# A fused first attention step, rows of x gathered during the sort, and places written in two stages

### What does this kernel compute?

```python
# L0, spline convolution: K = 5 knots a side
xk  = jnp.einsum('ni,kio->nko', x, W)
msg = sum(basis(edge_attr)[:, None] * xk[src, idx])     # four corners of the cell
agg = jax.ops.segment_max(msg, dst, num_segments=N)
...
# L1, per layer: scores, a softmax over the edges of one src, three steps of propagation
h = layernorm(x)
t = lambda W, att: jnp.einsum('mhd,hd->mh', jnp.tanh((h @ W).reshape(n, 2, 64)), att)
scores = leaky_relu(t(W_h, att_h)[src] + t(W_t, att_t)[dst] + s_r[edge_type])
m = segment_max(scores, src); e = jnp.exp(scores - m[src]); w = e / segment_sum(e, src)[src]
A = 0.85 * w
Z = h for both heads
for _ in range(3):
    Z = segment_sum(A[:, :, None] * Z[dst], src) + 0.15 * h
ent = Z.reshape(n, 128) @ W_o + x
```

### What does the change do?

Three parts. (1) The rows of x for spline layer 0 go into one tile for all 196 columns; 152 of its indirect gathers are issued in the sort's stage and 44 at the head of the spline stage. The basis tables are computed in the sort's stage. (2) Two of the place writes follow each group of scatters in spline layer 0 (98 of 196), and the rest stay behind the hidden rows. (3) Attention step 0 is computed inside the score stage, four columns at a time, with a running maximum and decaying sums; `join_peaks` rescales afterwards. The src and dst rows of every edge stay in the tile pair.

```diff
+IN_SORT = 152
...
-def sort_edges(nc, T, N, key_src, ...):
+def sort_edges(nc, A, E, T, N, key_src, ..., hatT, hat1, ahead):
+        basis = Basis(s, A, E, T, hatT, hat1, ident)
         @block.gpsimd
+            ahead.issue(pool, 0, IN_SORT)
         @block.tensor
+            basis.tensor(nc, pe)
         @block.scalar
+                if 3 <= n < 3 + basis.NB:
+                    basis.scalar(nc, act, n - 3)
         @block.vector
             dve.wait_ge(s_packed, 4)
+            basis.vector(nc, dve)
-def basis_tables(nc, A, E, T, hatT, hat1, ident):
+class Basis:
...
+    def vector(self, nc, dve):
...
+class Ahead:
+    def issue(self, pool, lo, hi):
+        nc = self.nc
+        last = pool.to_reg(self.N - 1)
+        for at in range(lo, hi):
+            nc.gpsimd.indirect_dma_start(
+                out=self.out[:, at, :], out_offset=None, in_=self.table[:, :],
+                in_offset=bass.IndirectOffsetOnAxis(ap=self.idx[:, at:at + 1], axis=0),
+                bounds_check=last, oob_is_err=False).then_inc(self.s_rows[at // self.BLOCK], 16)
+    def wait(self, eng, at):
+        eng.wait_ge(self.s_rows[at // self.BLOCK], 16 * self.BLOCK)
...
+            if ahead:
+                ahead.issue(pool, IN_SORT, T)
+                for g in range(NG):
+                    scatter(g)
+                    places.some(pool, WITH_SCATTER * g, WITH_SCATTER * (g + 1))
+            else:
...
-    def issue(self, pool):
-        nc, T = self.nc, self.T
+    def some(self, pool, lo, hi):
+        nc = self.nc
         last = pool.to_reg(self.N - 1)
-        for at in range(T):
+        for at in range(lo, hi):
             nc.gpsimd.indirect_dma_start(
                 out=self.table[:, :], out_offset=bass.IndirectOffsetOnAxis(ap=self.tabS["endrow"][:, at:at + 1], axis=0),
                 in_=self.tabS["pos1"][:, at:at + 1], in_offset=None, bounds_check=last,
                 oob_is_err=False).then_inc(self.s_placed, 16)
-        pool.wait_ge(self.s_placed, 16 * T)
+        self.done = hi
+    def issue(self, pool):
+        self.some(pool, self.done, self.T)
+        pool.wait_ge(self.s_placed, 16 * self.T)
...
-def attention_scores(nc, name, A, layer, T, N, HH, srcS, dstS, ident, srel, score, hdst, ptrS):
+def attention_scores(nc, name, A, layer, T, N, HH, srcS, dstS, ident, srel, score, pair, ptrS, tab, top, total, ends, EG):
+                if g >= RING:
+                    pool.wait_ge(s_xt, 2 * (g - RING + 1))
+                for at in range(g * GR, g * GR + GR):
+                    nc.gpsimd.indirect_dma_start(
+                        out=pair[:, at, 0:ROW], out_offset=None, in_=HH[:, :],
+                        in_offset=bass.IndirectOffsetOnAxis(ap=srcS[:, at:at + 1], axis=0),
+                        bounds_check=last, oob_is_err=False).then_inc(s_got[g % RING], 16)
...
+            for g in range(NG + 1):
+                if g < NG:
+                    pe.wait_ge(s_got[g % RING], 32 * GR * (g // RING + 1))
+                    if g >= 2:
+                        pe.wait_ge(s_xc, 2 * (g - 1))
+                    for t in range(GR):
+                        nc.tensor.transpose(psX[g % 2][:, t, 0, :], pair[:, g * GR + t, 0:D], ident[:, :])
+                        ins = nc.tensor.transpose(psX[g % 2][:, t, 1, :], pair[:, g * GR + t, ROW:ROW + D], ident[:, :])
+                        if t % 2:
+                            ins.then_inc(s_xt, 1)
+                if g:
+                    k = g - 1
+                    pe.wait_ge(s_xc, 2 * (k + 1))
+                    if k >= 2:
+                        pe.wait_ge(s_th, 2 * (k - 1))
+                    for t in range(GR):
                         for n in range(2):
+                            ins = nc.tensor.matmul(psS[k % 2][:, t, n * P:(n + 1) * P], xT[:, k % 2, t, n, :], w[:, n, :],
                                                    start=True, stop=True)
+                        if t % 2:
+                            ins.then_inc(s_mm, 1)
...
+            def exponents(k):
+                act.wait_ge(s_low, 3 * (k + 1))
+                if k >= 2:
+                    act.wait_ge(s_run, 2 * GR * (k - 1))
+                nc.scalar.activation(ex[:, k % 2, :, :, :], low[:, k % 2, :, :, :], ACT.Exp).then_inc(s_exp, 1)
+            def shares(k):
+                q = k % SHORT
+                act.wait_ge(s_inv, k + 1)
+                act.wait_ge(s_run, 2 * GR * (k + 1))
+                if k >= SHORT:
+                    act.wait_ge(s_kept[q], 16 * (k // SHORT))
+                for t in range(GR):
+                    for hd in range(2):
+                        nc.scalar.activation(share[:, q, t, hd * D:(hd + 1) * D], run[:, q, t, hd * D:(hd + 1) * D],
+                                             ACT.Copy, scale=inv[:, q, t, hd:hd + 1]).then_inc(s_share, 1)
+            for g in range(NG + 2):
+                if g < NG:
+                    for half in range(2):
+                        act.wait_ge(s_xt, 2 * g + half + 1)
+                        if g >= 2:
+                            act.wait_ge(s_mm, 2 * (g - 1))
+                        cut = slice(2 * half, 2 * half + 2)
+                        nc.scalar.activation(xT[:, g % 2, cut, :, :], psX[g % 2][:, cut, :, :], ACT.Copy).then_inc(s_xc, 1)
+                    if g >= 2:
+                        act.wait_ge(s_prod, g - 1)
+                    for half in range(2):
+                        act.wait_ge(s_mm, 2 * g + half + 1)
+                        nc.scalar.activation(th[:, g % 2, 2 * half:2 * half + 2, :], psS[g % 2][:, 2 * half:2 * half + 2, :],
+                                             ACT.Tanh).then_inc(s_th, 1)
+                if 1 <= g <= NG:
+                    exponents(g - 1)
+                if g >= 2:
+                    shares(g - 2)
...
+            def scores(g):
+                at = slice(g * GR, (g + 1) * GR)
+                dve.wait_ge(s_got[g % RING], 32 * GR * (g // RING + 1))
+                nc.vector.tensor_copy(ptrS[:, at], pair[:, at, ROW + D]).then_inc(s_ptr, 1)
+                dve.wait_ge(s_th, 2 * (g + 1))
+                if g:
+                    dve.wait_ge(s_four, g)
+                nc.vector.tensor_tensor(prod[:, :, :], th[:, g % 2, :, :],
+                                        bcast(att[:, :, :].rearrange("p n d -> p (n d)"), 1, GR), ALU.mult).then_inc(s_prod, 1)
+                dve.wait_ge(s_prod, g + 1)
+                st.wait()
+                nc.vector.tensor_reduce(s4[:, :, :], prod[:, :, :].rearrange("p g (q d) -> p g q d", d=D),
+                                        AX.X, ALU.add).then_inc(s_four, 1)
+                dve.wait_ge(s_four, g + 1)
+                st.link(nc.vector.tensor_tensor(s2[:, :, :], s4[:, :, 0:2], s4[:, :, 2:4], ALU.add))
+                st.link(nc.vector.tensor_tensor(s2[:, :, :], s2[:, :, :], srel[:, at, 2 * layer:2 * layer + 2], ALU.add))
+                st.link(nc.vector.scalar_tensor_tensor(score[:, at, :], s2[:, :, :], 0.01, s2[:, :, :], ALU.mult, ALU.max))
+                for hd in range(2):
+                    st.did(nc.vector.tensor_tensor_scan(top[:, g * GR + 1:g * GR + GR + 1, hd], tab["neg"][:, at],
+                                                        score[:, at, hd], top[:, g * GR, hd:hd + 1], ALU.add, ALU.max))
+                st.wait()
+                if g >= 2:
+                    dve.wait_ge(s_exp, g - 1)
+                peak = top[:, g * GR + 1:g * GR + GR + 1, :]
+                nc.vector.tensor_tensor(low[:, g % 2, 0, :, :], top[:, g * GR:g * GR + GR, :], peak,
+                                        ALU.subtract).then_inc(s_low, 1)
+                nc.vector.tensor_tensor(low[:, g % 2, 1, :, :], score[:, at, :], peak, ALU.subtract).then_inc(s_low, 1)
+                dve.wait_ge(s_low, 3 * g + 1)
+                nc.vector.tensor_scalar(low[:, g % 2, 0, :, :], low[:, g % 2, 0, :, :], 0.0, None, ALU.min).then_inc(s_low, 1)
+            def sums(k):
+                at, q = slice(k * GR, (k + 1) * GR), k % SHORT
+                dve.wait_ge(s_exp, k + 1)
+                if k:
+                    dve.wait_ge(s_run, 2 * GR * k)
+                for hd in range(2):
+                    st.did(nc.vector.tensor_tensor(term[:, :, hd * D:(hd + 1) * D], pair[:, at, ROW:ROW + D],
+                                                   bcast(ex[:, k % 2, 1, :, hd], 2, D), ALU.mult))
+                st.link(nc.vector.tensor_tensor(decay[:, :, :], ex[:, k % 2, 0, :, :], bcast(tab["keep"][:, at], 2, 2),
+                                                ALU.mult))
+                if k >= SHORT:
+                    dve.wait_ge(s_share, 2 * GR * (k - SHORT + 1))
+                for t in range(GR):
+                    m = k * GR + t
+                    if m:
+                        dve.wait_ge(s_run, 2 * m)
+                    prev = run[:, (m - 1) // GR % SHORT, (m - 1) % GR, :] if m else before[:, :]
+                    for hd in range(2):
```

(163 more changed lines are left out.)

215 lines of the change are left out of this document (114 added, 101 removed).

### Where does the old version spend its time?

One profiled execution on the slowest core, in us unless ns is written; L12 is line 12 of the kernel. 1 busy time (PEld: TensorE's weight loads), 2 busy tenths in 40 slices (PEclk: granted clock), 3 DMA queues, 4 the chain that ended last, 5 costly groups with the idle time before them and its releaser, 6 DMA issues. The chain is left out here.

```text
span 8182.7 us, 60050 instructions
## 1 busy us (share of the span) xinstructions
PE 2930.3 (36%) x12038; PEld 2003.5 (24%) x12038; DVE 3843.0 (47%) x11048; ACT 2782.9 (34%) x8873; POOL 4642.1 (57%) x4606
## 2 busy tenths in 40 slices
PE   0598349932553013233552012241000005687000
PEld 0344324432432012233441012241000004454000
DVE  7354325476225642255226542275342127577357
ACT  2355225556113432244215332252000007343036
POOL 0377677765773577713771777704777750675720
PEclk9899779865555555565555555565555557787555
DMA  3011501185111332264111422184231127221133
GB/s 136 20 37 36 199 20 37 37 192 141 25 24 45 96 78 47 47 200 143 24 24 64 92 67 48 44 271 142 44 50 37 35 68 214 52 49 33 49 132 130
DMA packets 597092, 660.58 MB, mean 81 GB/s; under 512 B 370160, under 2 KB 439058, under 8 KB 596764
## 3 DMA queue, kind: packets, MB, share of 16 engines
q1 hardware_dynamic: 451660, 501.94, 19.3%
q0 software_dynamic: 145104, 155.24, 10.7%
HBM read 363.35 MB, written 302.63 MB: 81 GB/s over the span
## 5 line engine op out<-in xcount | busy, mean ns | idle before, releaser
L1954 POOL DMA_INDIRECT step_rows<-EG,ptrS x784 | 795.1, 1014 | 248.2 <-issue 197.0
L696 PE MATMUL spline_psV<-spline_Wr,spline_scaled 128*128 128x320 f32 (+1 forms) x2352 | 827.5, 480 | 0.0
L2010 ACT ACTIVATE step_share<-step_run,rz 128x64 f32<-128x64 f32 x2352 | 591.9, 335 | 451.4 <-DVE step_run L2052 451.4
L719 ACT ACTIVATE spline_tmp<-spline_psV,hat 128x64 f32<-128x64 f32 x1960 | 421.9, 337 | 447.9 <-PE spline_psV L696 447.9
L2036 DVE SCALAR_TENSOR_TENSOR step_rows<-hdst,step_rows 128x256 f32<-128x256 f32 x392 | 149.3, 423 | 896.1 <-DMA step_rows<-EG,ptrS 896.1
L2240 DVE SCALAR_TENSOR_TENSOR deg_run<-deg_run,tabD_keep,deg_rows 128x64 f32<-128x64 f32 x585 | 167.8, 287 | 681.9 <-DMA deg_rows<-EG,ptrD 507.3
L696 PEld LDWEIGHTS spline_psV<-spline_Wr,spline_scaled 128*128 128x128 f32 (+1 forms) x2352 | 397.2, 195 | 362.3 <-issue 240.1
L557 POOL DMA_INDIRECT att_rs<-HH,att_islot x392 | 402.8, 1027 | 142.8 <-issue 120.4
L557 POOL DMA_INDIRECT att_rd<-HH,att_islot x392 | 401.1, 1023 | 133.0 <-issue 110.9
L653 POOL DMA_INDIRECT byD<-spline_run,tabD_endown x392 | 391.6, 999 | 138.6 <-issue 113.0
L2185 POOL DMA_INDIRECT deg_rows<-EG,ptrD x392 | 399.3, 1019 | 123.9 <-issue 118.9
(11 more groups left out here) (632 smaller groups left out, 9257.2 us busy)
## 6 DMA issues: line engine op xcount, KB each, us to landing
EG<-step_share SPq DMA_DIRECT2D x196, 256.0 KB, 2.1
byD<-sort_z SPq DMA_DIRECT2D x25, 528.0 KB
hidden_agg<-byD SPq DMA_DIRECT2D x25, 528.0 KB, 8.2
H<-hidden_hrow SPq DMA_DIRECT2D x25, 528.0 KB, 7.3
HH<-nfirst_rout SPq DMA_DIRECT2D x25, 528.0 KB, 2.9
HH<-nent_rout SPq DMA_DIRECT2D x25, 528.0 KB
runs<-spline_run SPq DMA_DIRECT2D x98, 132.0 KB, 1.7
byS<-sort_z SPq DMA_DIRECT2D x25, 512.0 KB
```

What stands on the lines that cost most here:

```text
L696: ins = nc.tensor.matmul(psV[q % 2][:, j, 0:K * D], scaled[0:k, g % 2, c, t * P:(t + 1) * P], Wr[0:k, c, :, :].rearrange("k b o -> k (b o) ...
L719: nc.scalar.activation(tmp[:, q % 2, j, b, :], psV[q % 2][:, j, b * D:(b + 1) * D], ACT.Copy, scale=hat1[:, 2 * q + j, b:b + 1]).then_inc( ...
L1954: nc.gpsimd.indirect_dma_start(out=rows[:, r, t, :], out_offset=None, in_=EG[:, :], in_offset=bass.IndirectOffsetOnAxis(ap=ptrS[:, at:at + ...
L2010: nc.scalar.activation(share[:, q, t, hd * D:(hd + 1) * D], run[:, q, t, hd * D:(hd + 1) * D], ACT.Copy, scale=rz[:, g * GR + t, hd:hd + 1 ...
```

### What were the times without the change?

| | us |
|---|---|
| median of 3 executions | 8187.78 |
| lowest to highest | 8184.23 to 8223.08 |
| the profiled execution: time, span | 8184.4, 8182.7 |
| GpSimd (POOL) busy | 4642.1 (57%) |
| VectorE (DVE) busy | 3843.0 (47%) |
| TensorE (PE) busy | 2930.3 (36%) |
| ScalarE (ACT) busy | 2782.9 (34%) |
| granted TensorE clock, mean | 0.623 of full |

### What was predicted before the run?

GpSimd's indirect DMAs were taken to set the pace where the change acts, with one exception. Step 0 (-200), places (-120), spline layer 0 (-55) and basis (-25) sum to -400 us: about 7785 us, range 7690 to 7890.

### Did it help?

Faster: a run takes 5.3% less time than it did.

The changed kernel takes 7762.12 us (median of 4 executions, 7755.06 to 7770.87), the kernel before on the same chip 8186.0 us. The ratio is 0.9473, with a 95% interval of 0.9444 to 0.9503: 424 us less. 7785 us had been forecast, with a range of 7690 to 7890. The profiled execution has a span of 7769.1 us against 8182.7.

What follows compares the result with a forecast made beforehand.

Steps and rivals of the forecast that it cites:

- Step 0 hides beneath the score stage's gathers, -200: Score stage: step 0 hides behind GpSimd's gathers; about 110 us a layer saved, 10 given back by joining, -200 for two.
- A group of four columns takes 10.4 us for its eight gathers, and nothing is counted for contention: Score stage: eight gathers take about 10.4 us, VectorE's estimated 9.5 us stays just under; nothing counted for contention.
- 98 places leave the stretch behind the hidden rows, -120: Behind the hidden rows, where GpSimd works alone: half of 196 places leaves, 98 issues at 1.3 us, -120 us.
- Spline layer 0 becomes bound by TensorE at 9.2 us a group, -55: Spline layer 0: GpSimd issues 338 instead of 392, TensorE is next; a group takes 9.2 us instead of 10.4, -55.
- Basis beside the sort, -25: Sort stage: transposes and 25 copies move beside the sort's steps, some stretch them, VectorE's part stays on the path; -25 us.
- The 152 gathers of x last as long as the sort and delay it little: Sort stage: the 152 gathers need about 195 us, as long as the sort, and delay it little; no term in the sum.
- VectorE and ScalarE take turns and a group costs 15 us: Score stage rival: no overlap, 15 us a group instead of 10.4, 450 us given back, about 8235 us; slower: chance 0.03.

### Why was the prediction right in direction and sum, and where its terms missed?

The main cause of the 424 us is that work left the stages whose pace GpSimd sets by issuing indirect DMAs, or was laid beneath those issues. The parts were run one by one, each beside the kernel before on its chip: the attention layers put back cost 219 us, the other 98 places put back behind the hidden rows 123 us, the gathers of x put back as well 36 us, and the basis moved alone into the sort gives 25 us. They add up to 403 of the 424 us; each ratio is uncertain by 0.3 to 0.4% (25 to 33 us), except that of the basis (0.13%, 11 us). By the ratios alone the four are 230, 130, 47 and 27 us, which add up to 434 where the whole is 431. The sum of the forecast, 400 us, came close in part by luck: it had 19 us too little for the attention layers and 19 us too much for spline layer 0, and within the score stage two misses cancelled.

- *Step 0 hides beneath the score stage's gathers, -200.* Right in mechanism: from the first gather to VectorE's last instruction the stage lasts 576 us before and 575 us after, with VectorE busy 52.8 us of 82 in place of 22.0. Putting the attention layers back cost 219 us.
- *A group of four columns takes 10.4 us for its eight gathers, and nothing is counted for contention.* This step failed. The eight gathers of a group take 11.2 us (549 us for 49 groups): one in eight starts while VectorE multiplies two tiles of SBUF and is held until the product is over (1.77 us on average in place of 1.00). Without the product the two gather groups were busy 67 us less and the kernel took 7711.05 us; with the product in four instructions 62 us less, and 7700.33 us. It did not show in the sum, by luck, because the forecast had the old stage wrong by as much. It took the 64 instructions of GpSimd in 82 us of that stage for 64 gathers, when they were 60 and four copies, and so left out what the old stage lost: with a copy of indices and a wait of 0.79 us in front of every fourteen gathers, and shorter stalls under a product of 0.69 us, its 392 gathers lasted 544 us from first to last, and the new ones 549 us.
- *98 places leave the stretch behind the hidden rows, -120.* Right: with them put back the kernel took 7890.81 us, 123 us more, and spline layer 0, which takes them up, was no slower for it (its transposes span 439.4 us with the 98 writes and 439.7 without, in traces whose clock is at 1.00 from 296 us on).
- *Spline layer 0 becomes bound by TensorE at 9.2 us a group, -55.* The mechanism holds: TensorE is busy 82 of 82 us at 276 matmuls, against the forecast 277. The size was too large. The traces give 38 us from first transposes to the hidden rows (547.7 us before, 509.4 after). The forecast took 1.2 us off every one of the 49 groups, but in the kernel before GpSimd held TensorE only from 506 us on: up to there a group at the full clock took 9.3 us as it does now, and only the last 28 took 10.5 us, which makes 35 us. The profile before has this too, with 277 matmuls and TensorE full from 410 to 492 us.
- *Basis beside the sort, -25.* Right: 25 us for the basis alone.
- *The 152 gathers of x last as long as the sort and delay it little.* This was counted as nothing and cost 15 us. The gathers run from 38 to 241 us, 203 us and not 195, and the rest of the sort's stage is done by 236. The sort's own steps last 156 us with or without them, but the stage waits for the last one, and the next stage starts at 249.6 us instead of 234.1; 12 us of it are left at the first transposes of spline layer 0. So gathering the rows of x ahead is worth 36 us net.
- *VectorE and ScalarE take turns and a group costs 15 us*, the way to the slower side, did not come: between two issues GpSimd is idle 0.3 us and waits for neither.

The Trainium skill, page "SBUF — State Buffer", section "Who interferes with whom", says that a VectorE instruction with two SBUF inputs contends with a GpSimd instruction that reads SBUF, and that a tensor_reduce never does. The traces agree, with the issue of an indirect DMA as that GpSimd instruction: a gather that starts 0.3 us into the product of 1.23 us takes 1.79 us, and one that starts 0.14 us into the reduction of 1.22 us takes 1.00 us.

### What carries over to other kernels?

Where GpSimd issues indirect DMAs without a pause, count its issues stage by stage: moving them under a stage that another engine fills, or laying elementwise work beneath them, is worth close to their full 1.3 us each or the work's whole stage, as long as the next engine's busy time still fits. Both ends of the move need a look: the stage that is left is only shorter for as long as GpSimd held it (here 28 of 49 groups), and the stage that takes the issues ends no earlier than the last of them (here 15 us later). Count the issues by name, as a window's instructions can hold others. Then look at the longest VectorE instruction with two SBUF inputs in that stage: its timing is tied to the gathers' landing, so it can catch one issue in every group (here 47 of 49). Cutting it into shorter instructions kept the work and took 62 us off the gathers.

### What did the runs show of the hardware?

The issue of an indirect DMA that starts while VectorE runs a tensor_tensor with both inputs in SBUF ends 0.85 to 0.90 us after that instruction, for a product of 0.69 us as for one of 1.23 us; free of it the issue takes 1.00 us, so one that starts in the last 0.1 us of the product loses nothing. Nor does one that starts up to 0.04 us behind the product's start: 11 of the 86 gathers that start under a product in the kernel before, and 2 of 94 in the changed one, took 1.00 us. A tensor_tensor whose one input lies in PSUM does not hold the issue: in the hidden stage of the kernel before, all 25 place writes that start under such an addition took 0.98 us. One of them was issued at 874.09 us under the addition of 128x1024 at 873.59 us (1.23 us), and the one issued at 875.37 us under an addition from SBUF alone (874.85 us, 1.23 us) took 1.55 us:

```profile
873.59 1.23 DVE L1030 TENSOR_TENSOR hidden_tmp<-hidden_psO,hidden_agg 128x1024 f32<-128x1024 f32 x1 [1.78 <-PE hidden_psO L983]
874.85 1.23 DVE L1033 TENSOR_TENSOR hidden_tmp<-hidden_tmp,hidden_bias 128x1024 f32<-128x1024 f32 x1
```

```profile
874.09 0.98 POOL L838 DMA_INDIRECT places<-tabS_pos,tabS_endrow  x1 [0.31 <-issue]
875.37 1.55 POOL L838 DMA_INDIRECT places<-tabS_pos,tabS_endrow  x1 [0.30 <-issue]
```
